# Attention outputs turned by VectorE and moved by transfers, then summed, weighed and added by GpSimd

### What is the reference?

```python
# layer 0: masked attention, 8 heads of 64
h = relu(layernorm(x))
q, k, v = h @ Wq + bq, h @ Wk + bk, h @ Wv + bv        # split in heads
weights = softmax(q k^T / sqrt(64) + where(adj == 0, -1e9, 0))
x = x + (weights @ v).reshape(b, n, 512)
# layer 1: graph convolution
h = relu(layernorm(x))
norm_adj = adj * deg^-0.5[:, None] * deg^-0.5[None, :]
x = x + norm_adj @ (h @ W1) + b1
```

### Which lines change?

TensorE's transposes of `osum`, ScalarE's copy of the low half and VectorE's add of the halves, division and pair-3 adds are gone. Instead VectorE turns each head's whole PSUM bank (high and low half) in 32 x 32 blocks into one `stage` buffer, SyncE moves it with four transfers of 64 KB into one of two `landed` places, and GpSimd adds high and low, multiplies by the inverse sums and adds to `acc`, in three operations of 128 x 256 per head. The quarters in which a head is turned, moved, made and added stand in tables; TensorE may write an output bank again once it is turned. GpSimd also makes the negated mean and variance plus epsilon of both layer norms (two small operations, before two on VectorE), and the quarters of the second norm, of the bias `bv` and of the loads of `acc` move by up to four.

```diff
-X1_STATS = (5, 5, 6, 6)
-X1_RSTD = 7
-X1_APPLY = (8, 8, 10, 11)
-X1_HI = (9, 9, 11, 12)
-X1_LO = (10, 10, 12, 14)
-X_STATS = (26, 27, 28, 29)
+X1_STATS = (6, 6, 7, 7)
+X1_RSTD = 8
+X1_APPLY = (9, 9, 10, 11)
+X1_HI = (10, 10, 11, 12)
+X1_LO = (11, 12, 12, 14)
+X_STATS = (26, 27, 29, 30)
 X_RSTD = 30
 X_APPLY = (0, 1, 2, 3)
 X_LOAD = (22, 22, 23, 23)
@@ -61,8 +61,8 @@
 W1_LOAD, W1_SPLIT = 21, (25, 26, 27, 28)
 X_FIRST = dict(load=(0, 0, 1, 1), stats=(3, 3, 4, 4), rstd=5, apply=(6, 6, 7, 7))
 ADD_BIAS = (6, 6, 8, 10)
-ADD_BV = (15, 18, 20, 22)
-ACC_LOAD = (11, 11, 13, 14)
+ADD_BV = (18, 20, 22, 26)
+ACC_LOAD = (12, 13, 13, 15)
...
-def pair_after(n, later):
-
-    h = head_after(n, later)
-    return h // 2 if h is not None and h % 2 == 1 else None
-
-
-DIRECT = (3,)
-DIVIDED = PAIRS - len(DIRECT)
-
-
-def divided(p):
-
-    return p - sum(d < p for d in DIRECT)
-
-
-JOIN_LAG = (2, 2, 2, 2)
-
-
-def joined(b, n, first):
-
-    for p in range(PAIRS):
-        if pair_after(n, JOIN_LAG[p]) in (p, p - PAIRS):
-            return ours(b, pair_after(n, JOIN_LAG[p]), PAIRS, first)
+TURN_AT = (7, 11, 15, 21, 25, 28, 31, 35)
+MOVE_AT = (8, 12, 19, 22, 25, 28, 31, 35)
+MAKE_AT = (15, 16, 22, 24, 27, 30, 34, 37)
+ADD_AT = (18, 19, 23, 25, 28, 31, 34, 37)
+
+
+def heads_at(table, b, n, first):
+
+    return [(b - m // GB, h) for h, m in enumerate(table) if m % GB == n and not (first and m >= GB)]
...
-        osum = sb("osum", [P, 2, TB, P])
+        stage = sb("stage", [P, 4, TB, 32])
+        landed = sb("landed", [P, 2, 4, TB, 32])
...
+            def exchange_out(b, h):
+
+                sp.wait_ge(o_turned, HEADS * b + h + 1)
+                sp.sem_inc(sp_gate, 1)
+                need(sp, att_added, HEADS * b + h - 1)
+                for q in range(4):
+                    sp.dma_start(landed[:, h % 2, q].rearrange("p i r -> p (i r)"),
+                                 stage[32 * q:32 * q + 32].rearrange("c b i r -> c b (i r)")).then_inc(o_landed, 16)
...
+                    for done_head in heads_at(MOVE_AT, b, n, first):
+                        exchange_out(*done_head)
...
+            exchange_out(BATCH - 1, HEADS - 1)
...
                 if blocks_of_j[0] == 0 and half == 0:
 
-                    if h % 2 == 0:
-                        need(pe, o_done, HEADS * b + h - 1)
-                    else:
-                        pair_left(pe, b, h // 2 - 1)
+                    need(pe, o_turned, HEADS * b + h - 1)
...
-            def turn_out(b, p):
-
-                pe.wait_ge(o_done, HEADS * b + 2 * p + 2)
-                for i in range(TB):
-                    mm = nc.tensor.transpose(o_bank[1][:, P * i:P * i + P], osum[:, p % 2, i], ident[:])
-                mm.then_inc(o_turned, 1)
...
-            def o_lower_half(b, h):
-
-                act.wait_ge(pv_done, HALVES * b + 2 * (h + 1))
-                bb, p = (b, h // 2 - 2) if h > 3 else (b - 1, PAIRS - 2 + h // 2)
-                if p in DIRECT:
-                    need(act, o_turned, PAIRS * bb + p + 1)
-                else:
-                    need(act, att_added, DIVIDED * bb + divided(p) + 1)
-                rows = slice(HD * (h % 2), HD * (h % 2) + HD)
-                nc.scalar.copy(osum[rows, h // 2 % 2].rearrange("p i n -> p (i n)"), o_bank[h % 2][HD:P, :]).then_inc(o_lower, 1)
...
-            def o_add(b, h):
-
-                dve.wait_ge(o_lower, HEADS * b + h + 1)
-                rows = slice(HD * (h % 2), HD * (h % 2) + HD)
-                both = osum[rows, h // 2 % 2].rearrange("p i n -> p (i n)")
-                nc.vector.tensor_tensor(both, o_bank[h % 2][0:HD, :], both, ALU.add).then_inc(o_done, 1)
+            def turn_out(b, h):
+
+                dve.wait_ge(pv_done, HALVES * b + 2 * (h + 1))
+                nc.vector.sem_inc(dve_gate, 1)
+                need(dve, o_landed, 64 * (HEADS * b + h))
+                nc.vector.transpose(stage[:], o_bank[h % 2][:].rearrange("p (i c b) -> p b i c", i=TB, b=4)).then_inc(o_turned, 1)
...
-            def normalise_out(b, p):
-                dve.wait_ge(rsums_done, PAIRS * b + p + 1)
-                dve.wait_ge(o_turned, PAIRS * b + p + 1)
-                nc.vector.tensor_tensor(
-                    osum[:, p % 2].rearrange("p i (h d) -> p i h d", d=HD),
-                    o_bank[1][:].rearrange("p (i h d) -> p i h d", i=TB, d=HD),
-                    sums[:, 2 * p:2 * p + 2].rearrange("p h i -> p i h").unsqueeze(3).to_broadcast([P, TB, 2, HD]),
-                    ALU.mult).then_inc(att_done, 1)
-
-            def add_pair(b, p):
-                dve.wait_ge(rsums_done, PAIRS * b + p + 1)
-                dve.wait_ge(o_turned, PAIRS * b + p + 1)
-                dve.wait_ge(acc_biased, PAIRS * b + p + 1)
-                for i in range(TB):
-                    for e in range(2):
-                        cols = slice(P * p + HD * e, P * p + HD * e + HD)
-                        last = nc.vector.scalar_tensor_tensor(
-                            acc[:, i, cols], o_bank[1][:, P * i + HD * e:P * i + HD * e + HD],
-                            sums[:, 2 * p + e, i:i + 1], acc[:, i, cols], ALU.mult, ALU.add)
-                last.then_inc(pair_added, 1)
...
-                dve.wait_ge(moments_done[n], TB * (b + 1))
-                nc.vector.scalar_tensor_tensor(ln[n]["var"][:], ln[n]["mv"][:, :, 1], EPS, ln[n]["mv"][:, :, 1],
-                                               ALU.add, ALU.max).then_inc(var_done[n], 1)
-                nc.vector.scalar_tensor_tensor(ln[n]["mv"][:, :, 0], ln[n]["mv"][:, :, 0], -2.0, ln[n]["mv"][:, :, 0],
-                                               ALU.mult, ALU.add).then_inc(nmean_done[n], 1)
...
+                        for done_head in heads_at(TURN_AT, b, n, first):
+                            turn_out(*done_head)
+                        if n % HEADS == 5:
+                            invert_sums(b, n // HEADS)
...
+                pool.wait_ge(moments_done[n], TB * (b + 1))
+                nc.gpsimd.sem_inc(pool_gate, 1)
+                nc.gpsimd.tensor_scalar(ln[n]["mv"][:, :, 0], ln[n]["mv"][:, :, 0], -1.0, None, ALU.mult).then_inc(nmean_done[n], 1)
+                nc.gpsimd.tensor_scalar(ln[n]["var"][:], ln[n]["mv"][:, :, 1], EPS, None, ALU.add).then_inc(var_done[n], 1)
...
-            def add_attention(b, p):
-                pool.wait_ge(att_done, DIVIDED * b + divided(p) + 1)
-                pool.wait_ge(acc_biased, PAIRS * b + p + 1)
-                cols = slice(P * p, P * p + P)
-                nc.gpsimd.tensor_tensor(acc[:, :, cols], acc[:, :, cols], osum[:, p % 2], ALU.add).then_inc(att_added, 1)
+            def make_attention(b, h):
+
+                pool.wait_ge(o_landed, 64 * (HEADS * b + h + 1))
+                mine = landed[:, h % 2, 0:2]
+                nc.gpsimd.tensor_tensor(mine, mine, landed[:, h % 2, 2:4], ALU.add).then_inc(o_summed, 1)
+                pool.wait_ge(rsums_done, PAIRS * b + h // 2 + 1)
+                pool.wait_ge(o_summed, HEADS * b + h + 1)
+                nc.gpsimd.tensor_tensor(mine, mine, sums[:, h].unsqueeze(1).unsqueeze(3).to_broadcast([P, 2, TB, 32]),
+                                        ALU.mult).then_inc(att_made, 1)
+
+            def add_attention(b, h):
+                pool.wait_ge(att_made, HEADS * b + h + 1)
+                pool.wait_ge(acc_biased, PAIRS * b + h // 2 + 1)
+                to = acc[:, :, HD * h:HD * h + HD].rearrange("p i (q r) -> p q i r", q=2)
+                nc.gpsimd.tensor_tensor(to, to, landed[:, h % 2, 0:2], ALU.add).then_inc(att_added, 1)
...
+                    early = n == MAKE_AT[HEADS - 1] % GB
+                    if part_of and not early:
                         pt_lo_part(*part_of)
                     for p in range(PAIRS):
                         if ADD_BV[p] == n:
                             add_bv(b, p)
-                    done_pair = ours(b, pair_after(n, 4), PAIRS, first)
-                    if done_pair and done_pair[1] not in DIRECT:
-                        add_attention(*done_pair)
+                    for done_head in heads_at(MAKE_AT, b, n, first):
+                        make_attention(*done_head)
+                    for done_head in heads_at(ADD_AT, b, n, first):
+                        add_attention(*done_head)
+                    if part_of and early:
+                        pt_lo_part(*part_of)
```

More of the change, by code:

```diff
@@ L281, in gnn_layers @@
         done = {k: sem(f"{k}_done") for k in "XAKQVGL"}
-        dve_gate = sem("dve_gate")
+        dve_gate, pool_gate = sem("dve_gate"), sem("pool_gate")
         stats_done = [sem(f"stats_done{n}") for n in range(2)]
@@ L298, in gnn_layers @@
         exchanged = [sem(f"exchanged{s}") for s in range(4)]
-        o_lower, o_done = sem("o_lower"), sem("o_done")
-        o_turned, rsums_done, att_done, att_added, pair_added = (
-            sem(n) for n in ("o_turned", "rsums_done", "att_done", "att_added", "pair_added"))
+        o_turned, o_landed, o_summed, rsums_done, att_made, att_added = (
```

(40 more changed lines are left out.)

### What did one profiled run look like?

One profiled execution on the slowest core, in us unless ns is written; L12 is line 12 of the kernel. 1 busy time (PEld: TensorE's weight loads), 2 busy tenths in 40 slices (PEclk: granted clock), 3 DMA queues, 4 the chain that ended last, 5 costly groups with the idle time before them and its releaser, 6 DMA issues.

```text
span 2945.5 us, 58953 instructions
## 1 busy us (share of the span) xinstructions
PE 2881.1 (98%) x16400; PEld 2501.2 (85%) x16400; DVE 2553.5 (87%) x5497; ACT 2224.4 (76%) x4116; POOL 1904.7 (65%) x1123
## 2 busy tenths in 40 slices
PE   6899999999999999999999999999999999999997
PEld 5788888888888888888888888888888888888885
DVE  6988888888888888888888888888888888888884
ACT  5777777877777777777777778777777777777773
POOL 1567666666666666656676666676666666566763
PEclk9999999999999999999999999999999999999998
DMA  5656655665656665656666556656566656566662
GB/s 151 164 144 158 156 146 145 159 157 145 163 143 153 154 163 143 156 148 152 153 159 154 146 146 158 157 146 164 143 153 155 162 142 155 148 152 153 148 153 66
DMA packets 374716, 442.68 MB, mean 150 GB/s; under 512 B 44176, under 2 KB 306320, under 8 KB 374672
## 3 DMA queue, kind: packets, MB, share of 16 engines
q1 hardware_dynamic: 374672, 442.15, 59.7%
HBM read 72.88 MB, written 33.55 MB: 36 GB/s over the span
## 4 chain that ended last, share of the span: by engine, by line
PE 90%; DVE 3%; DMA 2%; SPq 2%; issue 2%; ACT 1%; POOL 1%; DVEq 0%; ACTq 0%; POOLq 0%
PE group_bank L424 56%; PE score_bank L480 15%; PE o_bank L504 15%; PE o_bank L514 2%; PE group_bank L468 2%; DMA KS<-KS 1%; SPq L369 1%; DVE blocks L775 1%; DVE score_bank L765 1%; SPq L360 0%; POOL PTLO L1008 0%; DVE stats L818 0%; DVE KS L742 0%; DVE hT L750 0%; ACT hn L630 0%
## 5 line engine op out<-in xcount | busy, mean ns | idle before, releaser
L1008 POOL TENSOR_TENSOR PTLO<-PTLO,PTHI 128x1024 fp32r<-128x1024 f32 x512 | 1231.1, 2404 | 749.6 <-ACT PTHI L612 749.1
L605 ACT ACTIVATE score_bank<-score_bank,nmin 128x512 f32<-128x512 f32 x1024 | 678.2, 662 | 415.8 <-DVE nmin L765 403.6
L765 DVE CUSTOM_DVE_ANT_0 score_bank<-score_bank,mask 128x512 f32<-128x512 f32 x1024 | 711.0, 694 | 238.5 <-PE score_bank L480 225.9
L775 DVE STREAM_TRANSPOSE blocks<-score_bank 128x512 f32<-128x512 f32 x1024 | 727.9, 711 | 61.7 <-ACT score_bank L605 58.9
L480 PE MATMUL score_bank<-KS,QS 128*128 128x512 f32 x2048 | 654.8, 401 | 24.3 <-DVE blocks L775 13.2
L504 PE MATMUL o_bank<-PTHI,VS 128*128 128x256 f32 x2048 | 539.7, 286 | 8.0 <-POOL PTLO L1008 7.8
L612 ACT CAST PTHI<-PTLO 128x1024 fp32r<-128x1024 f32 x512 | 536.8, 1048 | 12.4 <-DMA PTLO<-blocks 5.6
L504 PE MATMUL o_bank<-PTLO,VS 128*128 128x256 f32 x2048 | 530.9, 281 | 0.0
L504 PEld LDWEIGHTS o_bank<-PTHI,VS 128*128 128x128 f32 x2048 | 387.6, 189 | 43.2 <-POOL PTLO L1008 6.2
L504 PEld LDWEIGHTS o_bank<-PTLO,VS 128*128 128x128 f32 x2048 | 386.3, 189 | 31.7
L424 PE MATMUL group_bank<-AT,H 128*128 128x512 f32 x1524 | 401.0, 399 | 10.0 <-DVE H L959 9.7
(11 more groups left out here) (78 smaller groups left out, 3431.7 us busy)
## 6 DMA issues: line engine op xcount, KB each, us to landing
PTLO<-blocks SPq DMA_DIRECT2D x2048, 128.0 KB, 2.7
KS<-KS SPq DMA_DIRECT2D x256, 256.0 KB, 4.1
hn<-in_x_dram SPq DMA_DIRECT2D x128, 256.0 KB, 4.2
acc<-in_x_dram SPq DMA_DIRECT2D x128, 256.0 KB, 2.9
out_dram<-res SPq DMA_DIRECT2D x128, 256.0 KB, 2.6
blocks<-in_L_gnn_Wk_dram SPq DMA_DIRECT2D x1, 1024.0 KB, 7.7
res<-in_L_gnn_Wq_dram SPq DMA_DIRECT2D x1, 1024.0 KB, 10.0
acc<-in_adj_dram SPq DMA_DIRECT2D x1, 1024.0 KB, 12.2
```

The source lines that it names most:

```text
L605: nc.scalar.activation(scores[:], scores[:], ACT.Exp, scale=-1.0, bias=nmin[:, h, i:i + 1], accum_out=sums[:, h, i:i + 1]).then_inc(exp_do ...
L765: nc.vector.tensor_tensor_reduce(scores[:], scores[:], mask[:, i], 1.0, 3.4e38, ALU.add, ALU.min, nmin[:, h, i:i + 1]).then_inc(masked, 1)
L775: nc.vector.transpose(to[:, :, :, i % 2], score_bank[score_place(m)][:].rearrange("p (j c b) -> p b j c", j=TB, b=4)).then_inc(turned, 1)
L1008: nc.gpsimd.tensor_tensor(PTLO[:, k % 4], PTLO[:, k % 4].bitcast(F32), PTHI[:, k % 2].rearrange("p m q r -> p q m r").bitcast(F32), ALU.su ...
```

### How fast was the old version?

| | before |
|---|---|
| time, median of 3 (lowest to highest) | 2949.87 us (2949.4 to 2952.0) |
| profiled execution: time / span | 2947.26 us / 2945.5 us |
| granted TensorE clock, mean | 0.993 |
| DMA queue of the kernel, share of 16 engines' span | 59.7% |
| `PTLO<-blocks` transfer, issue to landing, median | 2.7 us |
| TensorE waits for GpSimd's `PTLO` (L1008), whole run | 7.8 us in 5 waits |
| GpSimd's subtraction for one low part (L1008), mean | 2404 ns |
| TensorE waits for VectorE's `osum` (L783), whole run | 2.6 us in 2 waits |
| chain that ended last, TensorE's share | 90% |

### What happened to the run time?

The kernel now needs 4.2% more time.

The kernel became slower: 3075.05 us median of 4 runs (3068.86 to 3079.67) against 2949.64 us (median of 4 of the kernel before), a ratio of 1.0424 with a 95% interval of 1.0411 to 1.0437. The profiled execution has a span of 3077.9 us and a mean granted TensorE clock of 0.970, where it was 2945.5 us and 0.993.

A forecast was written before the change was run, and what follows sets the result against it. The prediction took TensorE to bound the kernel: 2949.9 us, less about 60 us for transposes and waits for summed halves, plus 6 us for tail and scattered waits, gave about 2896 us, between 2884 and 2932 us.

The forecast's parts named there:

- TensorE bounds the kernel, so what leaves its list leaves the time: Whole kernel: TensorE, busy 98% of the span, sets the time; removed work shortens it if nobody else becomes late.
- TensorE's transposes are worth 57.6 us: TensorE's list: removing 128 sets of four transposes, one per pair of heads, saves 0.45 us each, 57.6 us in all.
- It has room at 59.7%: Transfer queue: four more transfers per head make it busier, but it has room at 59.7%.
- The allowance of 3 us for scattered waits: Whole run: about 3 us added to the forecast time for scattered waits.
- GpSimd in order as the strongest way to slower: GpSimd's low parts of the weights: 2.4 us wait in 32 batches, 77 us, about 2973 us; slower by over 0.2%: 0.11.
- The tail of the last batch, 2 to 3 us longer: Last batch's end: a transfer and GpSimd's three operations replace short steps, making the tail 2 to 3 us longer.

### Why was the prediction wrong?

The forecast was 2896 us, the kernel took 3075 us. The main cause first. SyncE issues every transfer of this kernel, one after the other, and each of the new ones holds its queue for 0.6 us: four per head, 256 heads, 2.49 us a set, 637 us of new issue time. In each batch the doubling of K for the next batch (the two transfers that copy K's rows into the other half of the partitions) stands behind such sets in SyncE's list; it was issued so late that TensorE stood still for 3.3 us, 101.6 us in the whole run against 5.7 us before, and 30 of these 31 stops were followed by a stretch at a lower granted clock. The four transfers per head alone, added to the kernel before with nothing else changed, made this wait (102.6 us) and took it from 2948 to 3139 us; the changed kernel with the same transfers at the end of their quarter in SyncE's list (a quarter is one of the 32 steps of a batch), behind the doubling of K, took 2940 us and not 3075; with one transfer of the same bytes per head in place of four, straight from partition to partition, it took 2911 us.

**TensorE bounds the kernel, so what leaves its list leaves the time.** The condition in this step, that nobody else becomes late, is what broke. TensorE was idle for 64.4 us of the span before and for 181.4 us after, and its share of the chain that ended last fell from 90% to 37%.

**TensorE's transposes are worth 57.6 us.** As busy time this was right. With one transfer per head, where the clock was undisturbed (0.992), TensorE was busy for 2824.2 us against 2881.1 us before: 56.9 us less. The span fell by 38.0 us only, as TensorE was idle for 83.3 us against 64.4 us; 26.1 us of that were still waits for K.

**"It has room at 59.7%" for four more transfers per head.** This is the step that failed: the transfers stood in the sum at nothing beyond a longer tail and the allowance for scattered waits. The 59.7% is the share of the time of the 16 DMA engines, which carry the bytes. They did have room: the share rose to 65.9%, block transfers still landed 2.7 us after their issue, and with the sets at the end of their quarter the same bytes took a share of 69.6% in 2940 us. The engine that writes out the transfers has a share of its own, and that was not looked at. It could be read before the change: SyncE's queue needed some 2.5 us for each four block transfers, 512 times, about 1280 us, and about 145 us for the doublings (estimates from the length of one issue, 0.6 us), beside its loads and stores; its main wait, 1001.1 us, was the room that it had, and the change took 637 us of it. That wait is down to 373.6 us after. On average that would still fit; but the room lies where SyncE waits for VectorE, and in the quarters ahead of the doubling there was none left: in the stretch looked at, the queue was issuing for 10.6 of the 11.56 us up to the end of the doubling's issue.

The Trainium skill, page "Perfetto Trace Analysis", section "What 'DMA-bound' means", names them apart as two things that a DMA-bound kernel can be bound on: particular DMA engines, and the issuing engine's sequencer when its track is solid with DMA slices. This trace agrees for that stretch: from 1519.61 to 1531.17 us SyncE's queue is issuing in nearly every moment, while the DMA share is 0.72 there (0.67 in mid run).

**The allowance of 3 us for scattered waits** was therefore missed in kind: one wait of 3.3 us a batch, not scattered ones. TensorE's idle time grew by 117.0 us, 95.9 us of it in the wait for K. The sum closes like this, by the two profiled spans, which differ by 132.4 us: idle time of TensorE +117.0 us; its busy time +15.4 us, in which the transposes' -57 us are hidden, so that some 72 us are matmuls that ran at a lower clock. The mean granted clocks give the same by another way: 0.970 of 3077.9 us is 92.3 us short of full speed, 0.993 of 2945.5 us is 20.6 us short, 71.7 us more (an estimate, good to some 3 us, as the clocks are rounded). A stop of 3.13 us was followed by 4.5 us at a granted clock of 0.64, in which neighbouring matmuls started 0.22 us apart instead of 0.12 us.

**GpSimd in order as the strongest way to slower**, with a wait of 2.4 us a batch for a low part of the weights and about 2973 us. One wait a batch did come, but for another engine, and with the clock behind it the time went 102 us beyond that figure. GpSimd came out at 2326.6 us where about 2280 us were forecast, as its operations of 128 x 256 took 740, 614 and 736 ns and not 650. TensorE's wait for it grew from 7.8 to 17.0 us only, and leaving out one of its three operations, 155 us of work, gave 0.3% back. The same form of reasoning, an engine that works its list in order and has a needed item behind the new ones, holds for SyncE, and was not applied to it.

**The tail of the last batch, 2 to 3 us longer.** TensorE's last long wait, for the second norm's `H` of the last batch, grew from 9.7 to 15.5 us, by 5.8 us.

**ScalarE as the issuer is no way out here.** With the same transfers issued by ScalarE, the wait for K went down to 11.5 us, but the kernel took 3048 us: what stood behind a set in ScalarE's list waited for its issues, 2.4 us a set and 607.5 us in all, and its roundings and exponents became what others waited for. The Trainium skill, page "DMA: Bandwidth & Descriptors", section "Issuing engines are not separate DMA queues", says that issuing from several engines saves only the time it takes to initiate a transfer, "which is usually small relative to the DMA itself". The first half agrees with these traces: SyncE was rid of the issue time, while the share of the DMA engines stayed at 65.9% (56.4% and 9.5% of the two queues) and the transfers landed no sooner (the new ones in 3.0 us after their issue, from SyncE in 2.1 us). For the second the measurement decides: an issue on SyncE took 0.6 us beside 2.1 us to landing, which is not small, and while the landings of a set overlap, its issues follow one another.

What stays open: exchanging only the one set ahead of K's doubling gave 89.4 us, moving all sets behind their neighbours gave 134.6 us, and which of the other sets brought the remaining 45 us was not separated, though TensorE's wait for K fell with them from 53.5 to 32.0 us. Nor were the 24 waits for K that are left with a single transfer per head, 26.1 us, nor whether an issue's length hangs on the instruction or on its runs of bytes.

### What carries over to other kernels?

Before adding transfers, read the issuing engine like any other engine: the length of one issue in the timeline, times their number, against its waits, and in each stretch who stands behind the new ones in its list. The busy share of the DMA engines said nothing about that here. Put transfers that the bounding engine needs soon ahead of those that can wait; here that order alone was worth 134.6 us, more than twice what the change took off TensorE.

### What did the runs show of the hardware?

- A transfer of 64 KB with 128 runs of 512 bytes held SyncE's queue for 0.6 us, as long as one of 128 KB with runs of 1 KB (sets of four: 2.49 and 2.50 us), and a straight one of 256 KB with 128 runs for 0.51 us. In these transfers the bytes hardly mattered to the issuer.
- On ScalarE a set of four took 2.8 to 3.4 us of its queue in the stretch looked at. Instructions ahead of the set in the list could still start while it was issuing (five did between 1564.19 and 1566.97 us); those behind it started after it, with 607.5 us of idle time over 256 sets.
- TensorE's stops for K and its granted clock over the 4.5 us behind each: in the changed kernel, 31 stops of 2.98 to 5.76 us, 30 of them with 0.50 (the lower of the two levels, 1.2 GHz) to 0.68 behind; with one set exchanged, 11 of 31 lowered, after 1.77 to 4.55 us, and 20 at 1.00, after 0.52 to 2.20 us; with all sets at the end of their quarter, one of 30 lowered, after 4.29 us, and the others, up to 1.77 us, at 1.00. So taking a repeated stop from 3 to 1 us gave back more than the 2 us.
